# Last stage: normalized rows turned by a transposing DMA, with the second feed-forward half and the low-rank product one slot later

## The diff under test

Batch 0 is still turned by TensorE, in slot 1. For batches 1 to 15, ACT writes the high part of `y3` and POOL the low part, both untransposed, into `y3_p`; then SyncE issues one transposing DMA from `y3_p` into one of two `y3T` buffers. TensorE does the scores in one block, then the second feed-forward half of batch s-2 with its low rank, placed around the turning of the probabilities; attention; then gating and the first feed-forward half of batch s-1. DVE finishes softmax before the gating steps, which move to the end of its slot, and adds the result of batch s-2. The raw transposed context is loaded one slot further ahead; in slot 1 its load for batch 3 stands before the loads of batch 2's rows. The third natural chunk's low part moves to the next slot, and the attention's first pass no longer waits for low parts.

```diff
--- before.py
+++ after.py
@@ -1495,7 +1495,7 @@
                             prob_trailing(pool, 0)
                             norm3_root(pool, Q, 0)
                             pool.wait_ge(y3_ready, 1)
-                            natural_low(pool, 1, 1)
+                            natural_low(pool, 1, 1, range(3))
 
                     run_slots(pool, slot, SLOTS, 4)
 
@@ -1716,7 +1716,8 @@
 
             cn_raw = [sb("d_cn_raw0", [P, 3, D], F32), cn_raw_1]
             res = sb("d_res", [Q, 2, D], F32)
-            sb("d_gap", [Q, D + 4], F32)
+            y3T_even = sb("d_y3T0", [P, 2, KD, Q], F16)
+            sb("d_gap", [Q, D + 4 - KD * Q], F32)
             low = sb("d_low", [Q, LR], F32)
             low_p = sb("d_low_p", [Q, 2, P], F16)
             lowT = sb("d_lowT", [2 * LR, 2, Q], F16)
@@ -1724,7 +1725,7 @@
             gp = sb("d_gp", [Q, NG], F32)
 
             x3b = sb("d_x3b", [Q, 2, D], F32)
-            y3T = sb("d_y3T", [P, 2, KD, Q], F16)
+            y3T = [y3T_even, sb("d_y3T1", [P, 2, KD, Q], F16)]
 
             x3 = sb("d_x3", [Q, D], F32)
             y3 = sb("d_y3", [Q, D], F32)
@@ -1750,11 +1751,14 @@
             attended, x3_ready, x3b_ready = sem("d_attended"), sem("d_x3_ready"), sem("d_x3b_ready")
             y3_ready = sem("d_y3_ready")
             y3tr, y3T_hi, y3T_lo = sem("d_y3tr"), sem("d_y3T_hi"), sem("d_y3T_lo")
+            y3_hi, y3_lo = sem("d_y3_hi"), sem("d_y3_lo")
+            y3_turned = [sem(f"d_y3_turned{i}") for i in range(2)]
             ag_done, gate, gate_exp = sem("d_ag_done"), sem("d_gate"), sem("d_gate_exp")
             low_hi, low_lo, ltr, lowT_ready = sem("d_low_hi"), sem("d_low_lo"), sem("d_ltr"), sem("d_lowT_ready")
             ffn_done, res_ready = sem("d_ffn_done"), sem("d_res_ready")
             stored = [sem(f"d_stored{i}") for i in range(2)]
             norm3_measure, norm3_root, norm3_scaled = layernorm(sb, sem, "d_norm", neg_half)
+            y3_p = sb("d_y3_p", [Q, 2, D], F16)
             tg_b_ready, second_loaded = sem("d_tg_b_ready"), sem("d_second_loaded")
 
             SCALE = D ** -0.5
@@ -1793,7 +1797,10 @@
                                              ).then_inc(x3_ready, 1)
                 dve.wait_ge(x3_ready, 2 * s + 2)
                 norm3_measure(dve, x3[:, :], Q, s)
-                wait(dve, y3tr, s)
+                if isinstance(s, int) and s == 1:
+                    dve.wait_ge(y3tr, 1)
+                else:
+                    wait(dve, y3_lo, s - 1)
                 norm3_scaled(dve, y3[:, :], x3[:, :], Q, s).then_inc(y3_ready, 1)
 
             def bias_added(dve, p, s):
@@ -1846,11 +1853,13 @@
                 if isinstance(s, int) and s == 0:
                     pe.wait_ge(cn_first, 64)
                 else:
-                    pe.wait_ge(cn_lo, 3 * s)
+                    pe.wait_ge(cn_hi, 3 * s)
                 pe.wait_ge(pT_ready, 6 * (s + 1))
                 for h in range(2):
                     wait(pe, x3_ready, 2 * (s - 1) + h + 1)
                     for i, (a, b) in enumerate(PASSES):
+                        if h == 0 and i == 1 and not (isinstance(s, int) and s == 0):
+                            pe.wait_ge(cn_lo, 3 * s)
                         for c, (_, n) in enumerate(CH):
                             last = mm(a_ps[0:Q, h, :], pT1[0:n, a, c, :],
                                       cn[0:n, b, c, h * HALF:(h + 1) * HALF],
@@ -1885,8 +1894,9 @@
                 for c, (a, n) in enumerate(CH):
                     act.activation(cn[0:n, 0, c, :], cn_raw[p][0:n, c, :], ACT.Copy).then_inc(cn_hi, 1)
 
-            def natural_low(pool, p, b):
-                for c, (a, n) in enumerate(CH):
+            def natural_low(pool, p, b, chunks):
+                for c in chunks:
+                    a, n = CH[c]
                     pool.wait_ge(cn_hi, 3 * (b - 1) + c + 1)
                     pool.tensor_tensor(cn[0:n, 1, c, :], cn_raw[p][0:n, c, :], cn[0:n, 0, c, :], ALU.subtract
                                        ).then_inc(cn_lo, 1)
@@ -1904,22 +1914,29 @@
                 c_sync(sp)
 
                 def slot(j, p, s):
+                    if s == 1:
+                        load_raw(sp, B + 3, 3)
                     if later(s) and inside(s + 1, B):
-                        first = isinstance(s, int) and s == 1
-                        if not first:
-                            load_raw(sp, s + 1 + B, s + 1)
-                        else:
+                        first = s == 1
+                        if first:
                             for i in range(2):
                                 sp.wait_ge(x2_stored[i], 16 * (TILES // 2))
                             sp.wait_ge(t_stored, 32 * TILES)
                         load_rows(1 - p, s + 1)
                         if not first:
                             load_natural(sp, 1 - p, s + 1)
-                    if inside(s - 1, B):
-                        sp.wait_ge(res_ready, 2 * s)
-                        sp.dma_start(out[rows(s - 1, Q), :], res[:, 1 - p, :]).then_inc(stored[1 - p], 16)
-
-                run_slots(sp, slot, B + 2, 4)
+                    if inside(s - 2, B):
+                        sp.wait_ge(res_ready, 2 * (s - 1))
+                        sp.dma_start(out[rows(s - 2, Q), :], res[:, p, :]).then_inc(stored[p], 16)
+                    if s > 1 and s + 2 < B:
+                        load_raw(sp, s + 2 + B, s + 2)
+                    if later(s):
+                        sp.wait_ge(y3_lo, s)
+                        sp.dma_start(y3T[p].rearrange("p l k r -> p (l k) r"), y3_p.rearrange("p l c -> p (l c)"),
+                                     transpose=True).then_inc(y3_turned[p], 16)
+
+                for s in range(B + 2):
+                    slot(s // 2, s % 2, s)
                 for i in range(2):
                     sp.wait_ge(stored[i], 16 * (B // 2))
 
@@ -1930,14 +1947,19 @@
                 def slot(j, p, s):
                     if later(s):
                         prob_trailing(pool, s)
+                        if not (isinstance(s, int) and s == 1):
+                            natural_low(pool, p, s, range(2, 3))
                     if later(s) and inside(s + 1, B):
                         for k in range(KD):
                             split_low(pool, 1 - p, s + 1 + B, k)
                     if later(s):
                         norm3_root(pool, Q, s)
+                        pool.wait_ge(y3_hi, s)
+                        if not (isinstance(s, int) and s == 1):
+                            pool.wait_ge(y3_turned[1 - p], 16 * j)
+                        pool.tensor_tensor(y3_p[:, 1, :], y3[:, :], y3_p[:, 0, :], ALU.subtract).then_inc(y3_lo, 1)
                     if later(s) and inside(s + 1, B):
-                        pool.wait_ge(y3_ready, s + 1)
-                        natural_low(pool, 1 - p, s + 1)
+                        natural_low(pool, 1 - p, s + 1, range(2))
 
                 run_slots(pool, slot, B + 2, 4)
 
@@ -1945,28 +1967,40 @@
             def _(act):
                 c_scalar(act)
 
+                def splits(p, s, chunks):
+
+                    if later(s) and inside(s + 1, B):
+                        if chunks[0] == 0:
+                            act.wait_ge(scored1, s)
+                        for k in chunks:
+                            split_high(act, 1 - p, s + 1 + B, k)
+
                 def slot(j, p, s):
-                    if inside(s - 1, B):
-                        act.wait_ge(y3tr, s)
-                        act.activation(y3T[:, 0, :, :].rearrange("p (h k) r -> p h k r", h=2), y3_ps,
-                                       ACT.Copy).then_inc(y3T_hi, 1)
                     if later(s):
                         exponent(act, s)
+                    if isinstance(s, int) and s == 1:
+                        act.wait_ge(y3tr, s)
+                        act.activation(y3T[1 - p][:, 0, :, :].rearrange("p (h k) r -> p h k r", h=2), y3_ps,
+                                       ACT.Copy).then_inc(y3T_hi, 1)
+                    splits(p, s, range(4))
+                    if inside(s - 2, B):
+                        act.wait_ge(ltr, s - 1)
+                        act.activation(lowT[:, :, :], tr1[:, 1, 0:2 * Q].rearrange("p (l r) -> p l r", l=2),
+                                       ACT.Copy).then_inc(lowT_ready, 1)
+                    splits(p, s, range(4, 6))
+                    if later(s):
+                        probs_read(act, s)
+                    splits(p, s, range(6, KD))
+                    if later(s) and inside(s + 1, B):
+                        natural_high(act, 1 - p, s + 1, j + 1)
+                    if later(s):
+                        act.wait_ge(y3_ready, s + 1)
+                        if not (isinstance(s, int) and s == 1):
+                            act.wait_ge(y3_turned[1 - p], 16 * j)
+                        act.activation(y3_p[:, 0, :], y3[:, :], ACT.Copy).then_inc(y3_hi, 1)
```

(144 more changed lines are left out.)

## What the kernel has to compute

```python
# x: (16, 112, 1024), ctx: (16, 375, 1024)
x = x + tanh(g_xattn[0]) * xattn0(layernorm(x), ctx, Wq, Wk, Wv, Wo)
x = x + tanh(g_ffn[0]) * ffn0(layernorm(x), dequantized 4-bit weight)
# last stage, block three
Q = layernorm(x) @ Wq.T + bq ; K = ctx @ Wk.T + bk
x = x + tanh(g_xattn[1]) * (softmax(Q @ K.T / 32) @ ctx)
# last stage, block four
h = layernorm(x)
out = h @ W.T + b                                   # feed-forward, 1024 x 1024
probs = softmax(h @ gate_w.T + gate_b)              # four ranks: 8, 16, 32, 64
final = h @ A[:r].T @ B[:, :r].T                    # low rank, r of the largest prob
x = x + tanh(g_ffn[1]) * (out + final)
```

## Baseline

| what | value |
| --- | --- |
| median of 3 runs | 1918.85 us (1914.95 to 1918.99) |
| profiled execution, its own time | 1917.62 us |
| its span | 1915.8 us |
| TensorE matmul, busy over the span | 1883.7 us (98%) |
| VectorE / ScalarE / GpSimd | 61% / 38% / 38% |
| chain that ended last: TensorE, ScalarE, VectorE, DMA | 86%, 3%, 2%, 2% |
| TensorE busy, 1600 to 1700 us (last stage) | 99.74 of 100 us, granted clock 1.00 |
| the same stretch: DVE, ACT, POOL busy | 57.81, 43.98, 69.28 us |
| the same stretch: DMA share, rate | 0.62, 198 GB/s |
| TensorE waiting for ACT `d_y3T` L1951 in the last stage | 4.1 us in 2 places, longest 3.1 us |

### Its profile

How to read it: one execution, slowest core, us unless ns; L and a number is a source line. 1 busy time by engine, 2 the same in 40 slices (tenths; PEclk the granted TensorE clock), 3 DMA queues, 4 the chain that set the end, 5 groups by cost and what they waited for, 6 DMA issues and landing times.

```text
span 1915.8 us, 36623 instructions
## 1 busy us (share of the span) xinstructions
PE 1883.7 (98%) x13646; PEld 1241.7 (65%) x13646; DVE 1162.1 (61%) x2460; ACT 735.3 (38%) x1528; POOL 723.6 (38%) x719
## 2 busy tenths in 40 slices
PE   8999999999999999999999999999999999999998
PEld 3478888886556555555655547676666676666665
DVE  5745555535777777777778864434343445556554
ACT  5421111223565565656556531111111334444441
POOL 0000000212666665666666430101010247666672
PEclk9999999999999999999999999999999999999999
DMA  7435444534323343222235353333333686566661
GB/s 240 146 104 144 127 129 126 146 118 92 72 70 72 74 101 91 68 72 70 69 79 139 96 154 113 117 108 107 109 106 107 180 276 189 189 199 214 206 209 38
DMA packets 342045, 242.83 MB, mean 127 GB/s; under 512 B 272718, under 2 KB 309582, under 8 KB 337452
## 3 DMA queue, kind: packets, MB, share of 16 engines
q1 hardware_dynamic: 314812, 228.70, 41.8%
q10 hardware_dynamic: 27120, 12.60, 2.4%
HBM read 177.01 MB, written 57.94 MB: 123 GB/s over the span
## 4 chain that ended last, share of the span: by engine, by line
PE 86%; ACT 3%; DVE 2%; DMA 2%; issue 1%; POOL 0%; SPq 0%; DVEq 0%; ACTq 0%
PE a_pr L751 14%; PE b_kv_ps L1151 9%; PE c_x_ps L1628 9%; PE b_kv_ps L1155 9%; PE d_f_ps L2070 9%; PE b_o_ps L1197 7%; PE c_t_ps L1649 7%; PE d_a_ps L1855 3%; PE a_pr L747 3%; PE b_s_ps L1170 3%; PE c_f_ps L1682 3%; PE b_s_ps L1183 2%; PE b_s_ps L1181 2%; PE d_s_ps L1823 2%; DMA t_scratch<-c_tT 1%; DVE d_y3T L2025 1%
## 5 line engine op out<-in xcount | busy, mean ns | idle before, releaser
L941 POOL TENSOR_TENSOR b_probT<-b_exp,b_probT 128x448 f16<-128x448 f32 (+2 forms) x256 | 261.7, 1034 | 272.2 <-ACT b_probT L993 270.5
L503 POOL TENSOR_TENSOR cT<-ctx_raw,cT 128x375 f16<-128x375 f32 x256 | 219.6, 889 | 99.6 <-ACT cT L498 98.6
L1155 PE MATMUL b_kv_ps<-wkv_p,cT 128*128 128x384 f16 (+1 forms) x1152 | 226.6, 325 | 0.0
L1151 PE MATMUL b_kv_ps<-cT,wkv_p 128*128 128x375 f16 x1152 | 223.0, 322 | 1.1 <-DVE b_kT L1051 1.1
L751 PE MATMUL a_pr<-a_yT,proj_q_p 128*128 128x256 f16 x2016 | 221.2, 273 | 0.0
L751 PEld LDWEIGHTS a_pr<-a_yT,proj_q_p 128*128 128x128 f16 x2016 | 197.3, 98 | 23.6
L1197 PE MATMUL b_o_ps<-b_probT,b_v 128*128 128x448 f16 (+5 forms) x768 | 186.4, 352 | 0.0
L2070 PE MATMUL d_f_ps<-wo_early,d_y3T 128*112 128x512 f16 x768 | 176.2, 383 | 0.0
L1155 PEld LDWEIGHTS b_kv_ps<-wkv_p,cT 128*128 128x128 f16 (+1 forms) x1152 | 126.1, 109 | 76.8
L991 ACT ACTIVATE b_exp<-b_s_ps 128x448 f32<-128x448 f32 (+2 forms) x256 | 139.2, 544 | 80.4 <-PE b_s_ps L1183 70.1
L1151 PEld LDWEIGHTS b_kv_ps<-cT,wkv_p 128*128 128x128 f16 x1152 | 111.9, 97 | 87.7 <-DVE b_kT L1051 1.5
(11 more groups left out here) (215 smaller groups left out, 3065.3 us busy)
## 6 DMA issues: line engine op xcount, KB each, us to landing
ctx_raw<-in_ctx_t SPq DMA_DIRECT2D x32, 1500.0 KB, 7.8
d_cn_raw<-in_ctx_nat SPq DMA_DIRECT2D x32, 512.0 KB
b_qT<-qk_scratch SPq DMA_DIRECT2D x32, 336.0 KB, 4.4
o_scratch<-b_o SPq DMA_DIRECT2D x128, 84.0 KB, 1.9
qk_scratch<-a_heads SPq DMA_DIRECT2D x70, 144.0 KB, 2.1
d_cn_raw<-in_ctx_nat SPq DMA_DIRECT2D x16, 476.0 KB
x_scratch<-c_x SPq DMA_DIRECT2D x14, 512.5 KB, 3.6
tiles_in<-in_x SPq DMA_DIRECT2D x14, 512.0 KB, 4.7
```

What stands on the lines that cost most here:

```text
L503: pool.tensor_tensor(cT[:, p, 1, k, 0:S], ctx_raw[:, k, :], cT[:, p, 0, k, 0:S], ALU.subtract).then_inc(split_lo, 1)
L941: pool.tensor_tensor(pT[0:m, c, 1, :], ex[0:m, c, :], pT[0:m, c, 0, :], ALU.subtract).then_inc(p_lo, 1)
L1151: last = mm(kv_ps[:, k % 2, 0:S], wkv_p[:, w, d, k * P:(k + 1) * P], cT[:, p, u, d, 0:S], start=(r == 0), stop=(r == BLOCK - 1))
L1155: last = mm(kv_ps[0:n, k % 2, 0:KW], cT[:, p, u, d, a:a + n], wkv_p[:, w, d, KW:2 * KW], start=(r == 0), stop=(r == BLOCK - 1))
```

## Measured

Change in run time: +3.8%.

The changed kernel takes 1990.07 us (1988.81 to 1992.81, four runs) against 1918.49 us: 1.0379 times the time of before, 95% interval 1.0361 to 1.0397. It is about 71 us slower. The profiled execution has a span of 1987.4 us against 1915.8.

A forecast was written before the change was run, and what follows sets the result against it. TensorE was taken to bound the last stage. Savings of 11.9 us over slots 2 to 15 and 3 in slot 16, against 8 of idle and 1.7 of slow clock, gave about -5 us: 1913.5 us, between 1905 and 1925.

The forecast's parts named there:

- The strongest way to the other side: Last stage: GpSimd's splitting, transposing DMA and loads close a ring longer than TensorE's 21 us; 1928 us; slower overall 0.26.
- The gain of 0.85 us a slot: TensorE, slots 2 to 15: float32 transposes and small gaps go, 0.85 us a slot, 11.9 us in all.
- The start: Before batch 2's scores: rows' loads wait for split context and batch 3's load; TensorE idles 8 us, scores near 1590.5.
- The end: Slot 16: a turning, a wait of 1.0 us and a slow stretch behind it go, saving 3 us.
- Slow clock: TensorE after the idle before batch 2's scores: granted clock 0.66 for 5 us, adding 1.7 us.

## Afterwards

### Why the prediction was wrong

The prediction was about 5 us faster, 1913.5 us, between 1905 and 1925; the kernel took 1990.07 against 1918.49 us, 3.8% slower.

**Main cause.** In the changed kernel VectorE's small SBUF steps of the gating run just while GpSimd splits the normalized rows and the natural context, and are held until a GpSimd operation ends: in the median 1.9, 2.0 and 1.1 us for steps that take about 0.2 us undisturbed. In the slot looked at, this makes softmax 3.5 us late, and TensorE waits for the probabilities in nearly every slot and runs slowly behind the wait. With the gating scratch and the low-rank row in PSUM and the bias add moved behind the result, and all other work as it was, the kernel took 1917.37 us (called the kernel with PSUM steps below): 73 of its 1990 us were this blocking, the bias add's place included, and what it brought along, more than the whole 71 us that it had lost. The Trainium skill, "SBUF — State Buffer", section "Who interferes with whom", says that a VectorE operation in a two-port mode, which copies, casts and `tensor_scalar` can enter, and a GpSimd operation exclude each other for the whole instruction, and that the later one to issue waits. The traces agree: 1.9 us for a `tensor_scalar` on four numbers a row, ended by GpSimd's end, and 0.23 us with its operand in PSUM. They differ in one thing: in six of 16 slots that step went on past the end of the first GpSimd operation and was held over two or three in a row, 4.0 to 6.1 us.

**The step that failed** is the one that put the added work of the other engines at nothing: "ACT and POOL gain about 1 and 2 us of splitting a slot, and the transposing DMA has some ten us to land; I expect both to stay hidden, so nothing is added there." The amounts were right, 1.06 us for ScalarE's new operation and 2.12 us for GpSimd's, and GpSimd had idle time (161 us busy of 250). What was not asked is what runs on VectorE meanwhile. In place of nothing, the steady slots lost 59 us, 26.41 against 21.84 us a slot. With GpSimd's new operation cut to one column the kernel took 1940.60 us, 49 less. The change also moved gating to the end of VectorE's slot, next to GpSimd's conversion of the natural context, and the bias add next to the low part of the probabilities. Beside that add, with two SBUF inputs, GpSimd took 1.80 instead of 0.90 us for a piece on TensorE's path; with the add moved behind the result, the kernel took 1970.47 us, 20 less. The same section of the Trainium skill says that such an instruction contends with a GpSimd operation that reads SBUF, and the 1.80 and 0.90 us agree.

**It could have been read before.** In the steady slots of the kernel before, the first of the gating steps already lasted four times what it does undisturbed, beside a scan on the same four numbers (both over 13 slots: busy us, mean ns, idle before):

```profile
L1995 DVE TENSOR_SCALAR d_gp<-d_gp,d_small 112x4 f32<-112x4 f32 x13 | 11.7, 897 | 0.5
...
L1998 DVE TENSOR_TENSOR_SCAN d_small<-d_gp 112x4 f32<-112x4 f32 x13 | 2.2, 167 | 0.4
```

```profile
1705.91 0.90 POOL L1805 TENSOR_TENSOR d_prob_p<-d_prob,d_prob_p 112x375 f16<-112x375 f32 x1 [2.03 <-DVE d_prob_p L1785]
1705.93 0.90 DVE L1995 TENSOR_SCALAR d_gp<-d_gp,d_small 112x4 f32<-112x4 f32 x1
```

Its minimum over the stage is 0.23 us; at 0.90 it began and ended with GpSimd's low part of the probabilities. There TensorE did not wait for it, as softmax had gone ahead.

**The strongest way to the other side** named GpSimd, but the wrong mechanism: a ring of conversions and loads that takes longer than TensorE's work, and 1928 us. In the changed kernel the transposing DMA landed in 4.0 us, ScalarE's conversion of the natural context waited for TensorE's attention (63.7 us between 1600 and 1900) and not for its load, and in the kernel with PSUM steps the loads, 233 GB/s, did not hold back slots of 20.98 us.

**The gain of 0.85 us a slot was right in kind and somewhat small.** In the kernel with PSUM steps a slot took 20.98 against 21.84 us, 0.86 less, but that average holds slot 2 with its slow clock (23.24 us), which the forecast had priced apart. The 12 slots behind it took 20.79 against 21.85 us each, 1.06 less; where the 0.2 us more come from was not measured.

**The start was right in kind and short in size.** The forecast was that TensorE is ready for batch 2's scores at 1582.4 us, idles 8 us and starts them at 1590.5, with 1.7 us of slow clock behind. It was ready at 1585.9 and started at 1593.9; the idle of 8.0 us matches because both its ends came some 3.5 us late. The scores then took 6.3 instead of 4.0 us. The split context was done at 1583.5 and not 1579.5 us, since ScalarE's last two chunks now stand behind the probabilities, and slot 1 lost more to its own waits (3.8 and 0.8 us against 3.1). In the kernel with PSUM steps, batch 2's scores started 7.9 us later than in the kernel before (1596.35 against 1588.50), where 2 had been counted. These 6 us, less what the later slots gained beyond the forecast, are why it came out even (1917.37 us) and not 5 us faster. The loads' order was worth 4.5 us: with batch 2's rows ahead of batch 3's raw context it took 1912.84 us, ratio 0.9970 (0.9959 to 0.9982).

**The end** came out near the forecast. Of the work that slot 1 gave away, about 6.1 us comes back behind the last slots, less 3 us of slot 16 and 0.85 of slot 15, so 2.2 us more; from batch 15's scores on, that kernel took 45.0 against 43.4 us, 1.6 more.

**Slow clock.** It was priced at the start only. In a steady slot of the changed kernel, two waits of 1.9 and 1.6 us were followed by 3.56 us at a granted clock of 0.50 and 5.07 us at 0.77. The mean from 1620 to 1870 us was 0.90, and 1.00 in the kernel with PSUM steps. How the excess of 5.4 us over 20.98 a slot divides between waits and clock was not measured apart; the waits of the profile sum to about 43 us of the roughly 70 in the steady slots.

### What to carry to other kernels

Before moving work on VectorE or adding some on GpSimd, lay the two timelines side by side: here a step inside SBUF on a few numbers lasted until a GpSimd operation ended, at times the second or third in a row, and a chain of three such steps took some 6 us. Look in the trace of before for tiny steps with durations far above their minimum; they show which steps can be blocked. Operands in PSUM took the steps out of it here, but follow the chain to its end: the blocking moved to the next SBUF copies and hid a third of the gain, 26 of 73 us.

### What the runs showed of the hardware

- In one slot a VectorE `tensor_scalar` on 112 x 4 numbers lasted 1.90 us, a scan 2.04 us and a `tensor_scalar` on 112 x 3 1.91 us beside GpSimd operations of 2.1 us, each ending within 0.13 us of one of them. In six of 16 slots the first of these steps lasted 4.0 to 6.1 us, over two or three GpSimd operations in a row. With the scratch in PSUM (the scan's second input another row in SBUF) they lasted 0.23, 0.17 and 0.21 us in all 16 slots. Copies of 112 x 64 from float32 to float16 beside such operations lasted 2.07 us from SBUF in the median (0.19 at the least) and 0.22 us from PSUM.
- A GpSimd subtraction of 112 x 375 lasted 1.80 us behind a VectorE add with two SBUF inputs, and 0.90 us with the add moved away.
- After two waits of TensorE of 1.9 and 1.6 us the granted clock was 0.50 over 3.56 us, and after an idle of 8.0 us it was 0.63 over 6.32 us.
- A transposing DMA from SBUF to SBUF of 112 x 2048 float16 took SyncE 1.57 us to issue and landed in 4.0 us, both in the median, beside loads of some 190 GB/s.
